# Moving the softplus add and the key tables from GpSimd to VectorE in a selective-scan stage, and splitting the delta·u product

## The chip, the cores and the metric

One core of a Trainium2 chip runs the whole program. The time is the device time of one launch in microseconds. TensorE is called PE, VectorE DVE, ScalarE ACT, GpSimd POOL and SyncE SP.

## The reference

Sixty-four sequences of 64 tokens with 512 channels (4096 tokens) go through two blocks, all in f32:

```python
# block 1: x + selective_scan(per-sequence 64x64 mix of x)
x_dbl   = x @ x_proj_w.T                       # 128 + 2*16 columns
delta   = softplus(delta_r @ dt_proj_w.T + dt_proj_b)
h_t     = exp(delta_t * A) * h_{t-1} + (delta_t * u_t) * B_t     # 16 states per channel
y_t     = sum_n h_t * C_t + u_t * D
# block 2: x + ffn(attention(x)) ; its keys are projected, rms-normed, rotated
k = rms(x @ Wk.T, k_norm_scale);  k = k1*cos - k2*sin | k2*cos + k1*sin
```

The attention reads a paged cache in a window of 256, and the feed-forward runs on the half of the tokens that a router picks.

## The kernel before, in words

The kernel has two stages that follow each other. The first (`scan_block`) computes block 1 and the q, k, v rows of block 2; the second (`attention_ffn_block`) does the rest. The change touches the first only.

Channels lie on the 128 partitions (4 chunks of 128), tokens on the free axis. The work runs in 32 quarters, numbered s = 4t + q; a quarter covers 2 of the 4 channel chunks for 256 tokens, in 8 steps k = 0..7 of 4 states each. A quarter's step k is:

- ACT writes the decays exp(delta·A) of 4 states into PSUM (L481, four instructions);
- DVE multiplies delta·u by B (`times_b`, L776, 128x1024) and runs the recurrence over it (L812, 128x1024);
- POOL multiplies the states by C in place (L432, 128x1024), once the scan of that step has ended;
- PE sums the products in PSUM (L942).

Each engine executes its own list in the order written; semaphores count what is done. `hid` and `dbu` have four buffers (RING), the decays have two.

Around these eight steps hang smaller jobs. They run ahead of the scan or behind it, by their own group number g: groups of 128 tokens, 32 in all. Ahead of it: ACT turns the dt projection into delta. `add_bias` (L521, L522, step 5) writes relu(z) to `delta` and |z| to `sp_a`, four instructions each; `softplus_exp` (L529, step 0) and `softplus_ln` (L534, step 3) of the next quarter turn |z| into ln(1+exp(-|z|)); then POOL adds it to `delta` (`step`, L393, after step 4). DVE multiplies delta by u for two chunks at once (`prepare`, L785, 128x512, into PSUM) ahead of the scan of step 7, for the next quarter.

Behind it, from quarter 3 on: ACT copies q and k, v out of PSUM (L541 at the end of a quarter, L550 in step 1) and squares them, DVE sums the squares (L797, step 3), POOL builds the two key tables (`key_tables`, L398, after step 5) and, after step 6, does the rest of the rms norm and the rotation of the keys (L378 to L419). The first quarters of the list (t = -2 and t = -1) have no scan: there DVE works out block indices (L682 to L724) and the cosine and sine tables, while ACT and PE fill delta and u of the first tile.

Two orders matter here. On DVE, in step 7:

```python
if k == 7 and parts.next_scan:
    prepare(*after)
if k < 7 and parts.scan:
    times_b(t, h, q, k + 1)
```

and the scan after it, then `times_b(*after, 0)`. On POOL, L432 stands first in each step, and `weights`, `step`, `key_tables` and `rms`/`keys` follow it in steps 1, 4, 5 and 6.

Of the kernel before, what the change touches and what calls it, by code (L numbers as in the profile page):

```python
# [81 lines left out]
def scan_block(nc, A, S, W):  # L82
# [4 lines left out]
    with ExitStack() as ctx:  # L87
# [7 lines left out]
        decay = [psum[:, 2 * i:2 * i + 2, :].rearrange("p b t -> p (b t)") for i in range(2)]  # L95
        du = psum[:, 4, 0:2 * SUB].rearrange("p (c t) -> p c t", c=2)
        y = [psum[:, 5 + i, :] for i in range(2)]
# [23 lines left out]
        bcg = [sb(f"bcg{i}", [32, GRP]) for i in range(2)]  # L121
        sp_a = [sb(f"sp_a{i}", [P, NCH, GRP]) for i in range(2)]

# [241 lines left out]
        def _(pool):  # L365
# [29 lines left out]
            def key_tables(g):  # L395
                wait(pool, pool_k, 5 * g)
                for out, table, i in ((k_cos, cos, 0), (k_sin, sin, 1)):
                    pool.tensor_tensor(  # L398
                        out[:].rearrange("p (a f) -> p a f", a=2),
                        table[:, bass.ds(g * HALF, HALF)].unsqueeze(1).to_broadcast([P, 2, HALF]),  # L400
                        one_ks[:, i, :].rearrange("p (a f) -> p a f", a=2), ALU.mult).then_inc(pool_kt, 1)

            def keys(g, p):

                k = 5 * g
                pool.wait_ge(pool_kt, 2 * (g + 1))
                pool.wait_ge(pool_rs, g + 1)
# [14 lines left out]
            def quarter(t, h, q, parts):  # L422
# [3 lines left out]
                for k in range(8):  # L426
# [32 lines left out]
        def _(act):  # L459
            def quarter(t, h, q, parts):  # L460
# [35 lines left out]
                def take_u():  # L496
                    g = s + 5
                    act.wait_ge(pe_u, g + 1)
                    wait(act, dve_du, 4 * t + 2 * (q // 3))
                    wait(act, pe_res, 8 * t + 4 * (q // 3))  # L500
                    k = (q + 1) % 4
# [10 lines left out]
                def add_bias():  # L512
                    g = s + 5
                    act.wait_ge(pe_z, g + 1)
                    p, k, to = (q + 1) % 2, (q + 1) % 4, delta[h if q == 3 else 1 - h]
                    wait(act, pool_dl, g - 1)
                    wait(act, dve_du, 4 * t + 2 * (q // 3))
                    wait(act, act_exp, 32 * t + 16 * (q // 3))
# [12 lines left out]
                def softplus_ln():  # L531
                    g = s + 4
                    act.wait_ge(act_sp, 2 * g + 1)
                    nc.scalar.activation(sp_a[q % 2][:], sp_a[q % 2][:], ACT.Ln, bias=1.0).then_inc(act_sp, 1)  # L534

# [93 lines left out]
        def _(dve):  # L629
# [125 lines left out]
            def scales():  # L755
# [22 lines left out]

            def prepare(t, h, q):

                if q % 2 == 0:
                    dve.wait_ge(pool_dl, 4 * t + q + 2)
                wait(dve, dve_dbu, 8 * (4 * t + q))
                at, c = SUB * (q // 2), 2 * (q % 2)
                nc.vector.tensor_tensor(du, delta[h][:, c:c + 2, at:at + SUB], u[h][:, c:c + 2, at:at + SUB], ALU.mult  # L785
                                        ).then_inc(dve_du, 1)

            def quarter(t, h, q, parts):
                s = 4 * t + q

                def key_squares():

                    g = s - 3
                    dve.wait_ge(act_q, g + 1)
                    dve.wait_ge(act_kv, g + 1)
# [1003 lines left out]
```

## Time and profile before

| | us |
|---|---|
| median of 3 runs | 2102.5 (2097.93 to 2105.85) |
| the profiled execution | 2105.85, of it span 2103.8 |
| busy: PE, DVE, ACT, POOL | 1926.3, 1483.0, 1205.8, 1241.1 |
| busy in 300 to 400 us of the span: PE, DVE, ACT, POOL | 95.4, 100.0, 72.8, 92.1 |

The busy time of an engine over the whole span is a mean over two stages with different limits. The scan stage ends at about 1015 us; after it DVE is busy half of the time and PE nearly all of it. A stage is read from its own stretch.

### The profile page before, as it was taken

What the parts mean: (1) busy time and instruction counts of PE and PEld (TensorE: products, weight loads), DVE (VectorE), ACT (ScalarE), POOL (GpSimd) and SP (SyncE); (2) the same over time, 40 slices, a digit from 0 to 9 for tenths busy, and PEclk for the clock granted to TensorE, in tenths of its full rate; (3) what the DMA queues carried; (4) which work ended last, traced back from release to release, by engine and by line L of the source; (5) the groups of instructions that cost most, each with busy time, mean ns of one, the idle gap of its engine ahead of it and who ended that gap; (6) DMA issues with size and microseconds to landing.
All of it is one profiled execution on the core that took longest, in us unless ns stands there. A gap on an engine that the chain in (4) does not pass through costs nothing.

```text
span 2103.8 us, 33046 instructions
## 1 busy us (share of the span) xinstructions
PE 1926.3 (92%) x9664; PEld 1332.7 (63%) x9664; DVE 1483.0 (70%) x2568; ACT 1205.8 (57%) x3306; POOL 1241.1 (59%) x1258
## 2 busy tenths in 40 slices
PE   4779999999999999888399999999999999999999
PEld 3667777777677777664156756657566575665755
DVE  6699999999999999995277645555455554554412
ACT  2667777777777777554266645545455464554512
POOL 2378999999899998887677733443334433430000
PEclk8799999999999999999699999999999999999999
DMA  3422332333333322321686433342333323321011
GB/s 126 181 101 89 122 122 108 118 128 132 134 133 132 120 108 103 115 81 44 177 246 187 124 90 101 90 111 77 89 101 85 109 80 89 102 81 39 14 54 48
DMA packets 149525, 225.65 MB, mean 107 GB/s; under 512 B 49859, under 2 KB 109254, under 8 KB 144002
## 3 DMA queue, kind: packets, MB, share of 16 engines
q1 hardware_dynamic: 116306, 161.94, 22.4%
q0 software_dynamic: 31744, 61.07, 10.4%
q8 instruction: 63, 1.03, 0.2%
q10 hardware_dynamic: 1328, 0.91, 0.1%
q14 instruction: 84, 0.69, 0.1%
HBM read 211.44 MB, written 40.51 MB: 120 GB/s over the span
## 4 chain that ended last, share of the span: by engine, by line
PE 44%; POOL 2%; issue 2%; DMA 1%; DVE 1%; ACT 1%; POOLq 0%; DVEq 0%; ACTq 0%
PE attn_psum L1614 11%; PE attn_psum L1628 11%; PE attn_psum L1580 5%; PE attn_psum L1566 4%; PE attn_psum L1553 4%; PE attn_psum L1546 4%; PE attn_psum L1537 2%; PE attn_psum L1644 2%; PE attn_psum L1593 1%; POOL kv L1218 1%; DMA kv<-in_kv_rows,old_now 1%; POOL kv L1210 1%; PE attn_psum L1527 1%; DMA kv<-kv_scratch,new_now 0%; ACT xh L1299 0%
## 5 line engine op out<-in xcount | busy, mean ns | idle before, releaser
L432 POOL TENSOR_TENSOR hid<-hid,bc 128x1024 f32<-128x1024 f32 x256 | 611.9, 2404 | 78.2 <-DVE hid L812 77.3
L812 DVE TENSOR_TENSOR_SCAN hid<-scan_psum,dbu 128x1024 f32<-128x1024 f32 x256 | 580.9, 2269 | 6.9 <-ACT scan_psum L481 6.9
L942 PE MATMUL scan_psum<-hid,ident 128*128 128x256 f32 x2048 | 522.4, 386 | 62.2 <-POOL hid L432 61.9
L942 PEld LDWEIGHTS scan_psum<-hid,ident 128*128 128x128 f32 x2048 | 379.1, 191 | 228.9 <-issue 105.8
L481 ACT ACTIVATE scan_psum<-delta,neg_a 128x252 f32<-128x252 f32 x1024 | 424.8, 471 | 45.6 <-DVE hid L812 43.8
L1406 DVE CUSTOM_DVE_ANT_0 prob<-attn_psum,mask 128x336 f32<-128x336 f32 x256 | 120.5, 505 | 389.5 <-PE attn_psum L1546 389.2
L776 DVE TENSOR_TENSOR dbu<-scan_psum,bc 128x1024 f32<-128x1024 f32 x256 | 302.7, 1191 | 0.1
L1267 ACT COPY p_t<-attn_psum 112x384 f32<-112x384 f32 x256 | 121.3, 483 | 298.0 <-PE attn_psum L1553 298.0
L907 PE MATMUL scan_psum<-w_qkv,x 128*128 128x512 f32 x512 | 262.5, 598 | 8.0 <-ACT sq L542 2.4
L1628 PE MATMUL attn_psum<-w,ffn_hid 128*128 128x512 f32 x512 | 239.0, 596 | 9.5 <-DVE y_sb L1458 9.5
L1614 PE MATMUL attn_psum<-xs_in,w 128*128 128x256 f32 x1024 | 237.9, 387 | 0.6 <-ACT th L1300 0.5
L1210 POOL DMA_INDIRECT kv<-in_kv_rows,old_now x192 | 184.0, 958 | 87.8 <-POOL new_now L1206 48.8
L1218 POOL DMA_INDIRECT kv<-kv_scratch,new_now x192 | 195.2, 1017 | 63.0 <-issue 57.9
L1614 PEld LDWEIGHTS attn_psum<-xs_in,w 128*128 128x128 f32 x1024 | 194.4, 195 | 28.0 <-ACT th L1300 1.1
L1204 POOL COPY old_now<-idx_old 112x3 int32 (+1 forms) x64 | 16.2, 254 | 305.7 <-PE attn_psum L1566 305.6
L1261 ACT ACTIVATE prob<-prob,ntop 128x336 f32<-128x336 f32 x256 | 147.7, 591 | 4.6 <-DVE ntop L1406 4.6
L1251 ACT COPY k_t<-attn_psum 128x336 f32<-128x336 f32 x128 | 57.1, 446 | 148.6 <-PE attn_psum L1537 148.4
L1628 PEld LDWEIGHTS attn_psum<-w,ffn_hid 128*128 128x128 f32 x512 | 89.0, 190 | 83.9 <-issue 71.7
L1553 PE MATMUL attn_psum<-ident,prob 128*112 128x128 f32 x768 | 127.6, 281 | 0.0
L907 PEld LDWEIGHTS scan_psum<-w_qkv,x 128*128 128x128 f32 x512 | 95.5, 191 | 36.9 <-issue 20.6
L1580 PE MATMUL attn_psum<-w_o,o_t 128*128 128x512 f32 x256 | 118.3, 605 | 0.0
L1553 PEld LDWEIGHTS attn_psum<-ident,prob 128*112 128x112 f32 x768 | 88.9, 137 | 44.6 <-issue 33.2
(175 smaller groups left out, 2658.5 us busy)
## 6 DMA issues: line engine op xcount, KB each, us to landing
bc<-bc_scratch SPq DMA_DIRECT2D x32, 2048.0 KB, 7.2
q_scratch<-qg SPq DMA_DIRECT2D x32, 260.0 KB, 2.1
q_in<-q_scratch SPq DMA_DIRECT2D x32, 260.0 KB, 3.1
x_pair<-in_x_pairs SPq DMA_DIRECT2D x32, 256.0 KB, 2.7
xt<-in_x_tp SPq DMA_DIRECT2D x16, 512.0 KB, 8.5
x_scratch<-x SPq DMA_DIRECT2D x16, 512.0 KB, 2.9
kv_scratch<-kvg SPq DMA_DIRECT2D x32, 256.0 KB, 2.0
w<-in_w SPq DMA_DIRECT2D x8, 1024.0 KB
```

The lines of the kernel that those rows point to most:

```text
L432: pool.tensor_tensor(hid[:, r, :, :], hid[:, r, :, :], bc[q // 2][:, 4 * j:4 * j + 4, 1, :], ALU.mult).then_inc(pool_hc, 1)
L481: ex = nc.scalar.activation(decay[k % 2][:, SUB * i:SUB * i + SUB].rearrange("p (b t) -> p b t", t=T)[:, :, 1:T], delta[h][:, c, at:at + S ...
L776: nc.vector.tensor_tensor(dbu[:, k % RING, :, :], du[:, c % 2, :].unsqueeze(1).to_broadcast([P, 4, SUB]), bc[q // 2][:, 4 * j:4 * j + 4, 0 ...
L812: nc.vector.tensor_tensor_scan(hid[:, k % RING, :, :].rearrange("p n t -> p (n t)"), decay[k % 2], dbu[:, k % RING, :, :].rearrange("p n t ...
L907: mm = nc.tensor.matmul(pro, x1[b][:, j, at:at + GRP], w_qkv[:, j, D * i:D * i + D], start=(j == 0), stop=(j == NCH - 1))
L942: mm = nc.tensor.matmul(yc, ident[:], hid[:, k % RING, i, :], start=False, stop=(k % 4 == 3 and i == 3))
L1210: pool.indirect_dma_start(kv[s][:, c, :], None, A["kv_rows"], bass.IndirectOffsetOnAxis(ap=old_now[s][:, c:c + 1], axis=0)).then_inc(ld_ol ...
L1218: pool.indirect_dma_start(kv[s][:, c, :], None, S["kv_new"], bass.IndirectOffsetOnAxis(ap=new_now[s][:, c:c + 1], axis=0), bounds_check=NT ...
L1553: mm = nc.tensor.transpose(p_bank(m, u)[:, P * c:P * c + P], prob[u % 4][:, KC * c:KC * c + KC], ident[:])
L1580: mm = nc.tensor.matmul(a_bank, o_t[:, c, :], w_o[:, c, :], start=(c == 0), stop=(c == 3))
L1614: mm = nc.tensor.matmul(h_bank(t, s)[:, FT * i:FT * i + FT], w1[:, c, P * f:P * f + P], xs_in[:, c, :], start=(c == 0), stop=(c == NCH - 1))
L1628: mm = nc.tensor.matmul(y_bank(t, tt), ffn_hid[:, f, P * tt:P * tt + P], w2[:, f, :], start=(f == 0), stop=(f == NF - 1))
```

## The change

Five edits, all in the scan stage:

1. `add_bias` no longer writes relu(z) and |z|, eight instructions; it writes z once, four instructions (ACT, Identity), into a new tile `zg`. |z| is taken by one 128x512 instruction at the start of `softplus_exp`.
2. POOL's `step` is gone. DVE does relu and add in one instruction, max(z, 0) + sp_a, 128x512, in step 4 (`softplus`).
3. POOL's `key_tables` is gone. DVE does the two 128x64 products at the start of `key_squares`, in step 3.
4. `prepare` works on one chunk (128x256) and is called twice a quarter, in steps 2 and 6; `du` has one half of its PSUM bank for each parity.
5. In step 7 DVE's `times_b` of the next quarter stands ahead of the scan, where it stood behind it.

`zg` and `sp_a` now have one buffer each, so `add_bias` waits for DVE's softplus of the group before.

```diff
-            def step(t, h, q):
-                g = 4 * t + q + 4
-                pool.wait_ge(act_sp, 2 * (g + 1))
-                to = delta[1 - h][:, :, GRP * q:GRP * q + GRP]
-                pool.tensor_tensor(to, to, sp_a[q % 2][:], ALU.add).then_inc(pool_dl, 1)
...
                     if k == 1 and parts.gather:
                         weights(s + 6, q % 2)
-                    if k == 4 and parts.second:
-                        step(t, h, q)
-                    if k == 5 and parts.fourth:
-                        if isinstance(t, int) and s == 3:
-                            pool.wait_ge(rope_ok, 1)
-                        key_tables(s - 3)
...
+                    wait(act, dve_dl, g)
                     for c in range(NCH):
-                        z = pro[:, GRP * c:GRP * c + GRP]
-                        nc.scalar.activation(to[:, c, GRP * k:GRP * k + GRP], z, ACT.Relu, bias=dt_bias[:, c:c + 1])
-                        za = nc.scalar.activation(sp_a[p][:, c, :], z, ACT.Abs, bias=dt_bias[:, c:c + 1])
+                        za = nc.scalar.activation(zg[:, c, :], pro[:, GRP * c:GRP * c + GRP], ACT.Identity,
+                                                  bias=dt_bias[:, c:c + 1])
...
-                    nc.scalar.activation(sp_a[q % 2][:], sp_a[q % 2][:], ACT.Exp, scale=-1.0).then_inc(act_sp, 1)
+                    nc.scalar.activation(sp_a[:], zg[:], ACT.Abs).then_inc(act_sp, 1)
+                    act.wait_ge(act_sp, 3 * g + 1)
+                    nc.scalar.activation(sp_a[:], sp_a[:], ACT.Exp, scale=-1.0).then_inc(act_sp, 1)
...
+            def prepare(t, h, b, c):
+                n = 8 * t + 4 * b + c
+                if c == 0:
+                    dve.wait_ge(dve_dl, 4 * t + 2 * b + 2)
+                wait(dve, dve_dbu, 4 * (n - 1))
+                at = SUB * b
+                nc.vector.tensor_tensor(du[c % 2], delta[h][:, c, at:at + SUB], u[h][:, c, at:at + SUB], ALU.mult
                                         ).then_inc(dve_du, 1)
...
+                def softplus():
+                    g = s + 4
+                    dve.wait_ge(act_sp, 3 * (g + 1))
+                    wait(dve, act_exp, 32 * t)
+                    nc.vector.scalar_tensor_tensor(delta[1 - h][:, :, GRP * q:GRP * q + GRP], zg[:], 0.0, sp_a[:],
+                                                   ALU.max, ALU.add).then_inc(dve_dl, 1)
...
                 for k in range(8):
                     if k == 3 and parts.fourth:
                         key_squares()
-                    if k == 7 and parts.next_scan:
-                        prepare(*after)
+                    if k == 4 and parts.second:
+                        softplus()
+                    if k == 2 and parts.scan:
+                        prepare(t, h, q // 2, 2 * (q % 2) + 1)
+                    if k == 6 and parts.next_scan:
+                        prepare(after[0], after[1], after[2] // 2, 2 * (after[2] % 2))
                     if k < 7 and parts.scan:
                         times_b(t, h, q, k + 1)
+                    if k == 7 and parts.next_scan:
+                        times_b(*after, 0)
```

The first place is DVE from the scan of step 1 to that of step 4, in a quarter of the middle. Before (L812 is the scan, L776 is `times_b`, L797 the sum of squares):

```order
L812 SCALAR_TENSOR_TENSOR hid<-scan_psum,dbu 128x1024
L776 TENSOR_TENSOR dbu<-scan_psum,bc 128x1024
L812 SCALAR_TENSOR_TENSOR hid<-scan_psum,dbu 128x1024
L797 TENSOR_REDUCE n_ss<-sq 128x12
L776 TENSOR_TENSOR dbu<-scan_psum,bc 128x1024
L812 SCALAR_TENSOR_TENSOR hid<-scan_psum,dbu 128x1024
L776 TENSOR_TENSOR dbu<-scan_psum,bc 128x1024
L812 SCALAR_TENSOR_TENSOR hid<-scan_psum,dbu 128x1024
```

The same place in the changed kernel, where the scan is L810, `times_b` L754, `prepare` L764, the key tables L782 and softplus L774:

```order
L810 SCALAR_TENSOR_TENSOR hid<-scan_psum,dbu 128x1024
L764 TENSOR_TENSOR scan_psum<-delta,u 128x256
L754 TENSOR_TENSOR dbu<-scan_psum,bc 128x1024
L810 SCALAR_TENSOR_TENSOR hid<-scan_psum,dbu 128x1024
L782 TENSOR_TENSOR k_cos<-cos,one_ks 128x64
L782 TENSOR_TENSOR k_sin<-sin,one_ks 128x64
L789 TENSOR_REDUCE n_ss<-sq 128x12
L754 TENSOR_TENSOR dbu<-scan_psum,bc 128x1024
L810 SCALAR_TENSOR_TENSOR hid<-scan_psum,dbu 128x1024
L774 SCALAR_TENSOR_TENSOR delta<-zg,sp_a 128x4x128
L754 TENSOR_TENSOR dbu<-scan_psum,bc 128x1024
L810 SCALAR_TENSOR_TENSOR hid<-scan_psum,dbu 128x1024
```

Four instructions have come in between these scans, and each stands right behind a scan.

The second place is DVE at the end of a quarter, from the scan of step 5 to that of the next quarter's step 0. Before (L785 is `prepare`):

```order
L812 SCALAR_TENSOR_TENSOR hid<-scan_psum,dbu 128x1024
L776 TENSOR_TENSOR dbu<-scan_psum,bc 128x1024
L812 SCALAR_TENSOR_TENSOR hid<-scan_psum,dbu 128x1024
L785 TENSOR_TENSOR scan_psum<-delta,u 128x512
L812 SCALAR_TENSOR_TENSOR hid<-scan_psum,dbu 128x1024
L776 TENSOR_TENSOR dbu<-scan_psum,bc 128x1024 x2
L812 SCALAR_TENSOR_TENSOR hid<-scan_psum,dbu 128x1024
```

And in the changed kernel:

```order
L810 SCALAR_TENSOR_TENSOR hid<-scan_psum,dbu 128x1024
L764 TENSOR_TENSOR scan_psum<-delta,u 128x256
L754 TENSOR_TENSOR dbu<-scan_psum,bc 128x1024
L810 SCALAR_TENSOR_TENSOR hid<-scan_psum,dbu 128x1024
L754 TENSOR_TENSOR dbu<-scan_psum,bc 128x1024
L810 SCALAR_TENSOR_TENSOR hid<-scan_psum,dbu 128x1024
L754 TENSOR_TENSOR dbu<-scan_psum,bc 128x1024
L810 SCALAR_TENSOR_TENSOR hid<-scan_psum,dbu 128x1024
```

The product has moved one scan earlier and is half as wide, and the two scans around the quarter's end have one `times_b` between them instead of two.

The third place is POOL from the gather of step 1 to the key work of step 6. Before (L369 and L371 are the weight gather, L393 is `step`, L398 the key tables, L378 the first instruction of `rms`):

```order
L369 COPY w_now<-w_idx 128x1
L371 DMA w_rows<-in_w_cond,w_now 128x64
L432 TENSOR_TENSOR hid<-hid,bc 128x1024 x3
L393 TENSOR_TENSOR delta<-delta,sp_a 128x4x128
L432 TENSOR_TENSOR hid<-hid,bc 128x1024
L398 TENSOR_TENSOR k_cos<-cos,one_ks 128x64
L398 TENSOR_TENSOR k_sin<-sin,one_ks 128x64
L432 TENSOR_TENSOR hid<-hid,bc 128x1024
L378 TENSOR_TENSOR n_r<-n_r 128x12
```

And in the changed kernel, with the multiplication by C at L417:

```order
L370 COPY w_now<-w_idx 128x1
L372 DMA w_rows<-in_w_cond,w_now 128x64
L417 TENSOR_TENSOR hid<-hid,bc 128x1024 x5
L379 TENSOR_TENSOR n_r<-n_r 128x12
L381 TENSOR_TENSOR n_r<-n_r,n_mh 128x12
```

POOL's list has lost three instructions a quarter between these multiplications; the key work behind step 6 stands as it did.

## Rows read from the trace of the kernel before

**Rows 1.** Busy time by stretch: stretch, length, PE, PEld, DVE, ACT, POOL, clock, DMA, GB/s.

```profile
300.00:400.00 100.00, 95.42 (x423) 71.14 (x422) 100.00 (x66) 72.83 (x201) 92.13 (x88) 1.00 0.36 135
1100.00:2103.00 1003.00, 972.61 (x5386) 629.40 (x5383) 498.70 (x1701) 494.91 (x1356) 348.76 (x433) 0.99 0.32 89
```

**Rows 2.** DVE's waits from 130 to 980 us: total, times, longest.

```profile
DVE hid L812 <- ACT scan_psum L481: 1.6, 2, 1.0
```

**Rows 3.** Single lines on DVE: count, duration ns min/median/max, first and last start.

```profile
L812 DVE TENSOR_TENSOR_SCAN hid<-scan_psum,dbu x256: 2251/2268/2290, 84.8 to 973.7; 128x1024 f32<-128x1024 f32 x128
L776 DVE TENSOR_TENSOR dbu<-scan_psum,bc x256: 1185/1186/1225, 77.1 to 970.3; 128x1024 f32<-128x1024 f32 x128
L785 DVE TENSOR_TENSOR scan_psum<-delta,u x31: 661/662/686, 106.8 to 945.7; 128x512 f32<-128x512 f32 x31
```

**Rows 4.** DVE in time order, one quarter: start us, duration us, instruction.

```profile
494.35 2.27 DVE L812 TENSOR_TENSOR_SCAN hid<-scan_psum,dbu 128x1024 f32<-128x1024 f32 x1
...
501.57 2.27 DVE L812 TENSOR_TENSOR_SCAN hid<-scan_psum,dbu 128x1024 f32<-128x1024 f32 x1
...
504.88 2.27 DVE L812 TENSOR_TENSOR_SCAN hid<-scan_psum,dbu 128x1024 f32<-128x1024 f32 x1
...
515.68 2.27 DVE L812 TENSOR_TENSOR_SCAN hid<-scan_psum,dbu 128x1024 f32<-128x1024 f32 x1
...
522.30 2.27 DVE L812 TENSOR_TENSOR_SCAN hid<-scan_psum,dbu 128x1024 f32<-128x1024 f32 x1
524.50 0.66 DVE L785 TENSOR_TENSOR scan_psum<-delta,u 128x512 f32<-128x512 f32 x1
525.09 2.27 DVE L812 TENSOR_TENSOR_SCAN hid<-scan_psum,dbu 128x1024 f32<-128x1024 f32 x1
```

**Rows 5.** DVE lines of the second stage with two SBUF inputs, as in rows 3.

```profile
L1369 DVE TENSOR_TENSOR q_cos<-rope,one_qs x32: 214/218/271, 1024.3 to 1931.2; 128x64 f32<-128x64 f32 x32
L1381 DVE TENSOR_TENSOR q_rot<-q_n,q_sin x64: 409/419/465, 1025.3 to 1939.5; 128x256 f32<-128x256 f32 x64
L1445 DVE SCALAR_TENSOR_TENSOR th<-th,xh x64: 685/692/752, 1159.4 to 2067.9; 128x512 f32<-128x512 f32 x64
```

**Rows 6.** One meeting of DVE and POOL in the prologue, then DVE's line over all.

```profile
26.63 1.25 POOL L393 TENSOR_TENSOR delta<-delta,sp_a 128x512 f32<-128x512 f32 x1 [12.02 <-ACT sp_a L534]
26.66 1.50 DVE L682 SCALAR_TENSOR_TENSOR bc<-bc,x 128x257 f32<-128x257 f32 x1
...
L682 DVE SCALAR_TENSOR_TENSOR bc<-bc,x x24: 484/485/1504, 15.5 to 28.7; 128x257 f32<-128x257 f32 x24
```

**Rows 7.** Single lines on POOL, as in rows 3.

```profile
L432 POOL TENSOR_TENSOR hid<-hid,bc x256: 2342/2360/2732, 87.2 to 980.3; 128x1024 f32<-128x1024 f32 x128
L393 POOL TENSOR_TENSOR delta<-delta,sp_a x32: 1255/1270/1883, 26.6 to 857.7; 128x512 f32<-128x512 f32 x32
```

**Rows 8.** POOL in time order around a quarter's end.

```profile
503.60 6.99 POOL L432 TENSOR_TENSOR hid<-hid,bc 128x1024 f32<-128x1024 f32 x3
...
512.56 4.67 POOL L432 TENSOR_TENSOR hid<-hid,bc 128x1024 f32<-128x1024 f32 x2
518.03 2.36 POOL L432 TENSOR_TENSOR hid<-hid,bc 128x1024 f32<-128x1024 f32 x1 [0.80 <-DVE hid L812]
...
524.65 2.73 POOL L432 TENSOR_TENSOR hid<-hid,bc 128x1024 f32<-128x1024 f32 x1 [0.17 <-DVE hid L812]
...
531.56 2.35 POOL L432 TENSOR_TENSOR hid<-hid,bc 128x1024 f32<-128x1024 f32 x1
```

**Rows 9.** ACT in time order: at a quarter's end, then in the prologue.

```profile
498.78 1.66 ACT L481 ACTIVATE scan_psum<-delta,neg_a 128x252 f32<-128x252 f32 x4
...
501.43 1.64 ACT L481 ACTIVATE scan_psum<-delta,neg_a 128x252 f32<-128x252 f32 x4
...
51.56 0.37 ACT L521 ACTIVATE delta<-scan_psum,dt_bias 128x128 f32<-128x128 f32 x1 [2.17 <-PE scan_psum L891]
...
53.75 1.28 ACT L606 ACT_TABLE_LOAD   x1
```

More of the change, by code:

```diff
@@ L95, in scan_block @@
         decay = [psum[:, 2 * i:2 * i + 2, :].rearrange("p b t -> p (b t)") for i in range(2)]
-        du = psum[:, 4, 0:2 * SUB].rearrange("p (c t) -> p c t", c=2)
+        du = [psum[:, 4, SUB * i:SUB * i + SUB] for i in range(2)]
         y = [psum[:, 5 + i, :] for i in range(2)]
@@ L121, in scan_block @@
         bcg = [sb(f"bcg{i}", [32, GRP]) for i in range(2)]
-        sp_a = [sb(f"sp_a{i}", [P, NCH, GRP]) for i in range(2)]
+        zg = sb("zg", [P, NCH, GRP])
+        sp_a = sb("sp_a", [P, NCH, GRP])
         qg = [sb(f"qg{i}", [P, QW]) for i in range(2)]
@@ L386, in rms @@
                 pool.tensor_tensor(qg[p][:, D:QW], n_r2[:, G:G + H], n_r0[:, G:G + H], ALU.mult).then_inc(pool_qr, 1)
-            def step(t, h, q):
-                g = 4 * t + q + 4
-                pool.wait_ge(act_sp, 2 * (g + 1))
-                to = delta[1 - h][:, :, GRP * q:GRP * q + GRP]
-                pool.tensor_tensor(to, to, sp_a[q % 2][:], ALU.add).then_inc(pool_dl, 1)
[L395 to L401, printed above, removed]
             def keys(g, p):
                 k = 5 * g
-                pool.wait_ge(pool_kt, 2 * (g + 1))
                 pool.wait_ge(pool_rs, g + 1)
@@ L498, in take_u @@
                     act.wait_ge(pe_u, g + 1)
-                    wait(act, dve_du, 4 * t + 2 * (q // 3))
-                    wait(act, pe_res, 8 * t + 4 * (q // 3))
+                    free = 8 * t + 4 * (q // 3)
+                    wait(act, dve_du, free)
+                    wait(act, pe_res, free)
                     k = (q + 1) % 4
@@ L528, in softplus_exp @@
                     act.wait_ge(act_z, g + 1)
-                    nc.scalar.activation(sp_a[q % 2][:], sp_a[q % 2][:], ACT.Exp, scale=-1.0).then_inc(act_sp, 1)
+                    nc.scalar.activation(sp_a[:], zg[:], ACT.Abs).then_inc(act_sp, 1)
+                    act.wait_ge(act_sp, 3 * g + 1)
+                    nc.scalar.activation(sp_a[:], sp_a[:], ACT.Exp, scale=-1.0).then_inc(act_sp, 1)
                 def softplus_ln():
                     g = s + 4
-                    act.wait_ge(act_sp, 2 * g + 1)
-                    nc.scalar.activation(sp_a[q % 2][:], sp_a[q % 2][:], ACT.Ln, bias=1.0).then_inc(act_sp, 1)
+                    act.wait_ge(act_sp, 3 * g + 2)
+                    nc.scalar.activation(sp_a[:], sp_a[:], ACT.Ln, bias=1.0).then_inc(act_sp, 1)
                 def take_q():
@@ L772, in times_b @@
                     dve.wait_ge(ld_bc[q // 2][k // 2], 16 * (t + 1))
-                if k == 0:
-                    dve.wait_ge(dve_du, 4 * t + q + 1)
+                if j == 0:
+                    dve.wait_ge(dve_du, 8 * t + 4 * (q // 2) + c + 1)
                 wait(dve, dve_h, e + 1 - RING)
-                nc.vector.tensor_tensor(dbu[:, k % RING, :, :], du[:, c % 2, :].unsqueeze(1).to_broadcast([P, 4, SUB]),
+                nc.vector.tensor_tensor(dbu[:, k % RING, :, :], du[c % 2].unsqueeze(1).to_broadcast([P, 4, SUB]),
                                         bc[q // 2][:, 4 * j:4 * j + 4, 0, :], ALU.mult).then_inc(dve_dbu, 1)
[L779 to L785, printed above, removed]
+            def prepare(t, h, b, c):
[5 more added lines that the diff above has]
+                nc.vector.tensor_tensor(du[c % 2], delta[h][:, c, at:at + SUB], u[h][:, c, at:at + SUB], ALU.mult
                                         ).then_inc(dve_du, 1)
@@ L789, in quarter @@
                 s = 4 * t + q
+                def softplus():
[4 more added lines that the diff above has]
+                                                   ALU.max, ALU.add).then_inc(dve_dl, 1)
                 def key_squares():
                     g = s - 3
+                    wait(dve, pool_k, 5 * g)
+                    for out, table, i in ((k_cos, cos, 0), (k_sin, sin, 1)):
+                        nc.vector.tensor_tensor(
+                            out[:].rearrange("p (a f) -> p a f", a=2),
+                            table[:, bass.ds(g * HALF, HALF)].unsqueeze(1).to_broadcast([P, 2, HALF]),
+                            one_ks[:, i, :].rearrange("p (a f) -> p a f", a=2), ALU.mult)
                     dve.wait_ge(act_q, g + 1)
@@ L815, in quarter @@
                         ).then_inc(dve_h, 1)
-                    if k == 7 and parts.next_scan:
-                        times_b(*after, 0)
                 if isinstance(t, int) and t == -2:
```

12 lines of the change are left out of this document (4 added, 8 removed).

## The prediction

> **What bounds the kernel now.** I read the busy times by stretch first, because the change lies in one stage only. In a stretch of the scan stage DVE is busy all of the time (100.00 us of 100), POOL 92, PE 95 and ACT 73; after 1100 us the picture turns, PE is busy 972.61 us of 1003 and DVE half [rows 1]. So the mean over the whole span says little, and the page's chain that ended last, which only reaches back to about 1015 us, does not speak of this stage at all. The waits of DVE agree: from 130 to 980 us it waited 1.6 us in all [rows 2]. Then single lines: the scan takes 2251 to 2290 ns and `times_b` 1185 to 1225, whatever POOL does beside them [rows 3]. Last the time order of DVE: from the scan of step 6 at 494.35 to the same scan at 522.30 a quarter takes 27.95 us [rows 4]. Every DVE microsecond added to a quarter lengthens it; every microsecond taken from POOL or ACT does not shorten it.
>
> From start to start a DVE instruction costs some 0.075 us less than its duration: scan to follower 522.30 to 524.50, 2.20 us for 2.27; the product 0.59 for 0.66 [rows 4]. A scan and a `times_b` together take 504.88 - 501.57 = 3.31, so `times_b` takes 1.11.
>
> **The change part by part.**
>
> *Softplus on DVE.* One 128x512 instruction with two SBUF inputs. The nearest row is L1445, same kind and size, 692 ns [rows 5], so 0.617 us from start to start. It stands in quarters 0 to 27 of the scan: 28 x 0.617 = 17.3 us. (The four in the prologue fall where DVE waits.) Its inputs come from ACT's step 3, and DVE wants them one scan later, so no wait.
>
> *Key tables on DVE.* Two 128x64 products, L1369 218 ns [rows 5], 0.143 each; quarters 3 to 31: 29 x 2 x 0.143 = 8.3 us. The wait in front of them, for the keys of the group before, is over early: POOL's L432 that follows those keys starts at 503.60 [rows 8], 2 us after the scan of step 0, and the tables come after that of step 2.
>
> *The product in two halves.* L1381, 128x256, 419 ns [rows 5] gives 0.344 each, 0.69 for two against 0.59: 32 x 0.10 = 3.1 us. That `times_b` now stands ahead of the scan of step 7 moves DVE work past DVE work and costs nothing by itself.
>
> *What POOL and ACT lose.* POOL's L393 (1.27 us) and its two tables, and on ACT eight small instructions become four and one. Neither bounds the stage. Their worth is zero there, and I look at what they expose below.
>
> *The meeting of DVE and POOL.* This is the largest term. In the prologue POOL's L393 started at 26.63 and DVE's L682 at 26.66; L682 then took 1.50 us, where its median is 485 ns [rows 6]. Both read two SBUF tiles. POOL's instruction had 1.22 us to go, DVE lost 1.02: the rest of POOL's instruction less 0.20. It also goes the other way: L432 takes 2360 ns but 2732 at most, and L393 up to 1883 instead of 1270 [rows 7]; the 2.73 at 524.65 is the L432 that starts behind DVE's L785 of 524.50 [rows 4, 8]. The scan and `times_b` have one input in PSUM and never stretch. L785 has two in SBUF and yet takes 661 to 686 ns, all 31 times [rows 3]: it stands right behind the scan of step 6, at the moment when POOL, caught up, still waits for that scan to be signalled. POOL's L432 starts 2.35 us after its scan starts (515.68 to 518.03), DVE's follower 2.20 after. DVE goes first by 0.15 us if POOL is idle, and is held if POOL is behind.
>
> The Trainium skill, "SBUF — State Buffer", section "Who interferes with whom", has this as a rule: a VectorE instruction with two SBUF inputs and a GpSimd instruction that reads SBUF exclude each other, and the one that starts first keeps the shared pair for its whole length. By it the hold would be the full remainder, some 0.2 us more each time than I take from the row, 5.6 us more over 28 meetings; the trace agrees in kind (1.50 us for 0.485).
>
> So each of the five new or moved two-input instructions has to be laid against POOL. Count time from the start of the scan of step 6 (S6), all in us. DVE: S6 0, `times_b` 2.20, S7 3.31, `times_b` 5.51, S0 6.62, `times_b` 8.82, S1 9.93, and the half product of step 2 wants to start at 12.13. POOL: L432 for S6 at 2.35. From that L432 to the next, which waits behind the key work, it is 531.56 - 524.65 = 6.91, less the 0.38 that the first was held, 6.53 [rows 8]. So L432 for S7 at 8.88, for S0 at 8.88 + 2.33 = 11.21 (three in 6.99 [rows 8]), until 11.21 + 2.36 = 13.57. The half product meets it 1.44 before its end and loses 1.44 - 0.20 = 1.24. That holds wherever the quarter before had key work: quarters 4 to 31, 28 x 1.24 = 34.7 us. It is the same in each, since both lists are fixed and POOL catches up afterwards.
>
> The other four: S2 starts at 12.13 + 1.24 + 0.34 + 1.11 = 14.82, the tables at 17.02, while POOL is at its gather (two L432 apart by the gather: 503.60 + 6.99 to 512.56, 1.97 us). L432 for S1 ends near 16.2, so the next starts near 18.2: no meeting, or with the small copy only. The sum of squares takes what a quarter leaves over, 27.95 - 8 x 3.31 - 0.59 = 0.88; tables, sum and `times_b` put S3 at 19.3, softplus at 21.5. POOL's L432 for S2 ends at 20.6: 0.9 us earlier, DVE goes first. The product of step 6 comes at 28.7, and L432 for S4 ends at 27.9: DVE goes first. S6 of the next quarter is at 30.1, which is 27.95 + 0.62 + 0.29 + 0.10 + 1.24 = 30.2 to within rounding.
>
> *Does ACT still deliver?* The decays of step 0 start at 498.78 and are done at 500.44; their scan starts at 501.57 [rows 4, 9], 1.1 us to spare. The scan of step 0 now comes 0.25 us earlier against the step 4 on which PE and ACT hang (a 0.59 product gone, a 0.34 one come): 0.9 left. The decays of step 1 (501.43) get |z| in front of them, about 0.55 for one more 128x512, and have some 0.9 to spare. Tight, but covered.
>
> *The prologue.* The meeting of 26.66 goes with L393, on DVE's index work that PE waits for: 1.0 us. `add_bias` takes 53.75 - 51.56 = 2.2 us for eight instructions [rows 9]; four fewer save 1.0, twice on the path to the first scan (before the sine table, and before the first decays; the others lie under a DMA or under PE's work). Together -3.0.
>
> *Sum.* 17.3 + 8.3 + 3.1 + 34.7 - 3.0 = 60.4 us. On the profiled execution, 2105.85, that is 2166; on the median of 2102.5, 3.35 lower, 2163. I forecast 2163.
>
> The bounds of the unknown price, the hold: zero if POOL has ended or gives way, and a full L432 (2.36) more if DVE, once held, also loses the next turn to the L432 that stands ready. The meeting of rows 6 speaks for DVE getting the next turn: L682 ended at 28.16, 0.28 after L393, which was its first chance.
>
> **The rivals.**
>
> *A: no hold.* If a product that writes PSUM is not held, or POOL's key work is over sooner than I lay it, the step 2 product costs nothing: 2163 - 35 = 2128. For it: L785 was never held. Against: it was never placed where POOL is behind, and it held POOL by 0.38.
>
> *B: DVE loses its turn, or softplus meets POOL too.* Either gives up to 28 x 2.3 = 64 more, 2227; half of it, if the margins of 0.9 us shift only in some quarters, 2195. For it: the margins are small. Against: softplus waiting makes POOL catch up.
>
> *C: ACT becomes late.* Were the decays of steps 0 or 1 late by 0.5 us in each of 28 quarters, 14 more, 2177.
>
> *D, the other side: DVE's steady work is slowed by POOL today.* If 55 us less POOL work (32 x 1.27 and 64 tables) sped up scan and `times_b`, the added work would be paid: 512 instructions a tenth of a microsecond faster would give 51 back, and with no hold that gives 2163 - 35 - 51 = 2077; it decides from 0.12 us each on. Against: the scan's least and greatest duration lie 39 ns apart, first ones without POOL beside them included [rows 3]. The most that can be had is the 17 ns between its median and its least.
>
> **How the numbers follow.** The forecast with its own range 2150 to 2178 has 0.60 (C lies within it), A 0.17, B 0.18, D 0.05. The range that should hold 8 in 10 takes in A's value and half of B: 2124 to 2200. A measurement of this kernel tells 0.5%, 10.5 us, from no change. Slower by over that is all of the forecast, A and B: 0.95; within it 0.03, faster 0.02, both from D.
>
> **What would show it.** Right: the quarter from scan to scan of step 6 grows from 27.95 to about 30.2; the half product has two sizes, about 0.4 us in step 6 and about 1.65 in step 2; softplus near 0.69, the tables near 0.22; DVE still 100 of 100 busy, POOL's share down to some 80; the second stage unchanged. Wrong: a half product with one size (A); softplus or a product above 2 us (B); a line of waits of DVE for ACT of more than some 10 us (C); a shorter scan or `times_b` (D).

## The result, and the profile after

The changed kernel takes 2161.84 us (median of 6 runs, 2154.86 to 2167.11), the kernel before 2103.97 beside it: a ratio of 1.0271, 95% interval 1.0252 to 1.0289, or 58 us more. The forecast was 2163 us. The profiled execution took 2162.24 us, of it span 2160.4; that is 56.6 us more span than before.

Busy time by stretch in the changed kernel, with the columns of [rows 1]:

```profile
300.00:400.00 100.00, 90.66 (x397) 66.58 (x396) 100.00 (x74) 68.24 (x182) 79.32 (x63) 1.00 0.29 105
1100.00:2103.00 1003.00, 972.43 (x5560) 630.73 (x5560) 525.70 (x1836) 519.25 (x1433) 393.64 (x485) 0.99 0.35 99
```

DVE is still busy all of the time in the scan stage; it now puts 74 instructions into 100 us where it had 66, and PE, ACT and POOL (79 for 92) are all less busy than before. The second stage is as it was. The waits of DVE from 130 to 1040 us:

```profile
DVE k_cos L782 <- POOL kvg L404: 4.5, 1, 4.5
DVE hid L810 <- ACT scan_psum L460: 0.8, 1, 0.8
```

The first comes after the last scan, the second is the only wait for the decays. So the loss is no idle time. It stands inside the durations (single lines; count, ns min/median/max, first and last start):

```profile
L810 DVE TENSOR_TENSOR_SCAN hid<-scan_psum,dbu x256: 2255/2272/2291, 79.3 to 1029.6; 128x1024 f32<-128x1024 f32 x128
L754 DVE TENSOR_TENSOR dbu<-scan_psum,bc x256: 1189/1195/1225, 73.1 to 1026.3; 128x1024 f32<-128x1024 f32 x128
L764 DVE TENSOR_TENSOR scan_psum<-delta,u x64: 397/404/1708, 72.5 to 1010.3; 128x256 f32<-128x256 f32 x64
L774 DVE SCALAR_TENSOR_TENSOR delta<-zg,sp_a x32: 656/658/710, 29.6 to 900.7; 128x512 f32<-128x512 f32 x32
L782 DVE TENSOR_TENSOR k_cos<-cos,one_ks x32: 192/192/2351, 171.8 to 1056.9; 128x64 f32<-128x64 f32 x32
```

Scan and `times_b` are nearly what they were, 4 and 9 ns longer in the median [rows 3]. The half product has a median of 404 ns and a maximum of 1708. Where the long ones are, the time order of one quarter shows; DVE first, the scan of step 6 of the quarter before, then from the scan of step 1:

```profile
486.76 2.27 DVE L810 TENSOR_TENSOR_SCAN hid<-scan_psum,dbu 128x1024 f32<-128x1024 f32 x1
...
496.70 2.27 DVE L810 TENSOR_TENSOR_SCAN hid<-scan_psum,dbu 128x1024 f32<-128x1024 f32 x1
498.90 1.69 DVE L764 TENSOR_TENSOR scan_psum<-delta,u 128x256 f32<-128x256 f32 x1
500.50 1.21 DVE L754 TENSOR_TENSOR dbu<-scan_psum,bc 128x1024 f32<-128x1024 f32 x1
...
503.83 0.19 DVE L782 TENSOR_TENSOR k_cos<-cos,one_ks 128x64 f32<-128x64 f32 x1
503.95 0.21 DVE L782 TENSOR_TENSOR k_sin<-sin,one_ks 128x64 f32<-128x64 f32 x1
504.08 0.94 DVE L789 TENSOR_REDUCE n_ss<-sq 128x12 f32<-128x768 f32 x1
...
508.27 0.66 DVE L774 SCALAR_TENSOR_TENSOR delta<-zg,sp_a 128x512 f32<-128x512 f32 x1
508.86 1.21 DVE L754 TENSOR_TENSOR dbu<-scan_psum,bc 128x1024 f32<-128x1024 f32 x1
...
515.50 0.40 DVE L764 TENSOR_TENSOR scan_psum<-delta,u 128x256 f32<-128x256 f32 x1
515.82 1.21 DVE L754 TENSOR_TENSOR dbu<-scan_psum,bc 128x1024 f32<-128x1024 f32 x1
516.95 2.27 DVE L810 TENSOR_TENSOR_SCAN hid<-scan_psum,dbu 128x1024 f32<-128x1024 f32 x1
...
547.13 2.27 DVE L810 TENSOR_TENSOR_SCAN hid<-scan_psum,dbu 128x1024 f32<-128x1024 f32 x1
```

and POOL beside it, three multiplications together and then the second of them by itself:

```profile
495.63 7.17 POOL L417 TENSOR_TENSOR hid<-hid,bc 128x1024 f32<-128x1024 f32 x3
...
497.94 2.35 POOL L417 TENSOR_TENSOR hid<-hid,bc 128x1024 f32<-128x1024 f32 x1
```

The product of step 2 wants to run at 498.90. POOL, late from its key work, started three multiplications in a row at 495.63; the second begins at 497.94 and ends at 500.29, 1.39 after the product's start. The product ends at 500.59, the one in step 6 of the same size takes 0.40, so it was held 1.29 us (1.28 from start to start). POOL in turn waited for it: its three took 7.17 us where they took 6.99 before [rows 8]. Tables, softplus and the product of step 6 are not held. The quarter, from one scan of step 6 to the next, is 547.13 - 516.95 = 30.18 us, for 27.95 [rows 4].

Over the stage the profile gives, in us:

| term | forecast | measured |
|---|---|---|
| softplus, 28 times | 17.3 | 16.5 (508.27 to 508.86, 0.59 each) |
| tables, 29 times | 8.3 | 7.3 (503.83 to 504.08, 0.25 the pair) |
| two halves for one whole, 32 times | 3.1 | 1.6 (2 x 0.32 for 0.59) |
| product of step 2 held, 28 times | 34.7 | 34.8 (26 at 1.28, one at 1.10, one at 0.41) |
| prologue, to the first scan | -3.0 | -5.5 (first scan at 79.3 for 84.8) |
| after the last scan | 0 | +0.7 |

From first to last scan it is 950.3 us for 888.9, 61.4 more; the four terms make 60.2 of it, and most of the rest is the scans and `times_b`, which are a few ns longer each. 61.4 - 5.5 + 0.7 is the 56.6 of the span.

### The profile page after: what moved, and what is told of

It reads as the page before. It is cut to its first block, busy times and chain, and to the rows that moved or that the text cites. A ratio compares the mean times of both kernels' runs of the same rounds, so it can differ in the third digit from the quotient of the medians.

```text
span 2160.4 us, 33041 instructions
## 1 busy us (share of the span) xinstructions
PE 1944.0 (90%) x9664; PEld 1344.5 (62%) x9664; DVE 1547.9 (72%) x2697; ACT 1199.8 (56%) x3210; POOL 1196.5 (55%) x1162
## 4 chain that ended last, share of the span: by engine, by line
PE 43%; issue 2%; POOL 2%; DMA 2%; DVE 1%; ACT 1%; DVEq 0%; POOLq 0%; ACTq 0%
PE attn_psum L1610 11%; PE attn_psum L1624 10%; PE attn_psum L1576 5%; PE attn_psum L1562 4%; PE attn_psum L1549 4%; PE attn_psum L1542 4%; PE attn_psum L1533 2%; PE attn_psum L1640 2%; PE attn_psum L1589 1%; DMA kv<-in_kv_rows,old_now 1%; POOL kv L1214 1%; POOL kv L1206 1%; PE attn_psum L1523 1%; DMA kv<-kv_scratch,new_now 0%; ACT xh L1295 0%
## 5 line engine op out<-in xcount | busy, mean ns | idle before, releaser
L417 POOL TENSOR_TENSOR hid<-hid,bc 128x1024 f32<-128x1024 f32 x256 | 620.6, 2434 | 192.9 <-DVE hid L810 192.3
L938 PE MATMUL scan_psum<-hid,ident 128*128 128x256 f32 x2048 | 540.1, 394 | 108.9 <-POOL hid L417 108.9
L810 DVE TENSOR_TENSOR_SCAN hid<-scan_psum,dbu 128x1024 f32<-128x1024 f32 x256 | 581.7, 2273 | 4.7 <-ACT scan_psum L460 4.6
L938 PEld LDWEIGHTS scan_psum<-hid,ident 128*128 128x128 f32 x2048 | 383.9, 194 | 286.6 <-POOL hid L417 143.8
L754 DVE TENSOR_TENSOR dbu<-scan_psum,bc 128x1024 f32<-128x1024 f32 x256 | 307.2, 1200 | 0.1
L1200 POOL COPY old_now<-idx_old 112x3 int32 (+1 forms) x64 | 20.7, 323 | 299.9 <-PE attn_psum L1562 299.8
L1562 PE MATMUL attn_psum<-p_t,kv 112*64 112x128 f32 x1536 | 113.4, 282 | 0.0
```

The costliest lines, as they stand in the source:

```text
L417: pool.tensor_tensor(hid[:, r, :, :], hid[:, r, :, :], bc[q // 2][:, 4 * j:4 * j + 4, 1, :], ALU.mult).then_inc(pool_hc, 1)
L754: nc.vector.tensor_tensor(dbu[:, k % RING, :, :], du[c % 2].unsqueeze(1).to_broadcast([P, 4, SUB]), bc[q // 2][:, 4 * j:4 * j + 4, 0, :], ...
L810: nc.vector.tensor_tensor_scan(hid[:, k % RING, :, :].rearrange("p n t -> p (n t)"), decay[k % 2], dbu[:, k % RING, :, :].rearrange("p n t ...
L938: mm = nc.tensor.matmul(yc, ident[:], hid[:, k % RING, i, :], start=False, stop=(k % 4 == 3 and i == 3))
```

## The experiments

All are compared with the kernel before on the same chip: 2101.19 us for the first four, 2102.36 for the other three.

**The split alone.** The kernel before with the product in two halves and DVE's order of the changed kernel; softplus and tables stay on POOL.

```diff
-                    if k == 7 and parts.next_scan:
-                        prepare(*after)
+                    if k == 2 and parts.scan:
+                        prepare(t, h, q // 2, 2 * (q % 2) + 1)
+                    if k == 6 and parts.next_scan:
+                        prepare(after[0], after[1], after[2] // 2, 2 * (after[2] % 2))
                     if k < 7 and parts.scan:
                         times_b(t, h, q, k + 1)
+                    if k == 7 and parts.next_scan:
+                        times_b(*after, 0)
```

> The kernel before with one part of the change alone: the product of delta and u in two halves, in steps 2 and 6, and the times_b of the next quarter ahead of the scan of step 7. Softplus and key tables stay on POOL. Theory H (the half product of step 2 is held until POOL's multiplication of the scan of step 0 ends): the hold does not need the new DVE work, so it is here too, 28 x about 1.25 = 35 us; the halves cost 1.6 to 3.1; in step 6 POOL is in its softplus add, whose last 0.4 us the product meets, some 0.2 x 28 = 6. Together +43 to +44: about 2147, and step 2 products of 1.6 to 1.7 us. Rival N (the products only stretch in company of the new DVE instructions, or the hold is a fixed cost of something else in the changed kernel): +2 to +3, about 2107, all products near 0.40 us.

Measured: 2153.48 us, ratio 1.0258 (1.0233 to 1.0283). The split brings 52 us without one instruction moved between engines. Its products, DVE's L786, with POOL's L432 and L393 around one of step 6 and around the longest:

```profile
494.98 1.73 DVE L786 TENSOR_TENSOR scan_psum<-delta,u 128x256 f32<-128x256 f32 x1
...
509.91 1.27 POOL L393 TENSOR_TENSOR delta<-delta,sp_a 128x512 f32<-128x512 f32 x1
510.74 0.72 DVE L786 TENSOR_TENSOR scan_psum<-delta,u 128x256 f32<-128x256 f32 x1
...
562.95 6.97 POOL L432 TENSOR_TENSOR hid<-hid,bc 128x1024 f32<-128x1024 f32 x3
568.73 5.01 DVE L786 TENSOR_TENSOR scan_psum<-delta,u 128x256 f32<-128x256 f32 x1
569.89 1.25 POOL L393 TENSOR_TENSOR delta<-delta,sp_a 128x512 f32<-128x512 f32 x1
571.11 2.34 POOL L432 TENSOR_TENSOR hid<-hid,bc 128x1024 f32<-128x1024 f32 x1
```

Rival N falls: the hold of step 2 is there, 1.32 us. The step 6 product is held 0.32 by the last 0.44 of L393, more than the 0.2 expected, some 3 us more over 27 quarters. And one product took 5.01 us: it met a multiplication and then lost two turns to POOL instructions that stood ready. It ends at 573.74, 0.29 after the third POOL instruction ends. That is rival B of the forecast, once in 64 products; with its 4.6 us and the 3 of step 6 the expected sum becomes 51. In the traces the scans, from first to last, take 49.7 us more than before (82.0 to 1020.6); the waits of 1.6 us for ACT [rows 2] are gone from it.

**The product whole again, in the changed kernel.**

```diff
-                    if k == 2 and parts.scan:
-                        prepare(t, h, q // 2, 2 * (q % 2) + 1)
-                    if k == 6 and parts.next_scan:
-                        prepare(after[0], after[1], after[2] // 2, 2 * (after[2] % 2))
+                    if k == 7 and parts.next_scan:
+                        prepare(*after)
```

(and `times_b` of the next quarter behind the scan of step 7, as before the change)

> The changed kernel with the product put back: 128x512, once a quarter, right behind the scan of step 6, and the times_b of the next quarter behind the scan of step 7. Softplus and key tables stay on DVE. Theory H: the hold of 34.8 us and the 1.6 us of the halving go, about 2126, still 22 us above the kernel before, which is the plain length of softplus and tables (16.5 + 7.3) and the products less the prologue's gain. Rival N (POOL's relief or the added DVE work carries the whole loss): at or near 2162.

Measured: 2123.85 us, ratio 1.0118 (1.0091 to 1.0146). The line of its product and of its scan:

```profile
L762 DVE TENSOR_TENSOR scan_psum<-delta,u x32: 670/674/720, 71.7 to 965.0; 128x512 f32<-128x512 f32 x32
L804 DVE TENSOR_TENSOR_SCAN hid<-scan_psum,dbu x256: 2261/2280/2328, 78.5 to 993.3; 128x1024 f32<-128x1024 f32 x128
```

No product is held, and of the 58 us over the kernel before 22.7 are left: 35 are gone, where 36.4 were expected. From first to last scan the trace has 914.8 us, 25.9 more than before. Softplus and tables as plain work make 23.8 of it, on an engine that has no spare time. Nearly all of the rest is that `k_cos` now meets the last 0.17 us of a multiplication and is held for some 0.06:

```profile
L780 DVE TENSOR_TENSOR k_cos<-cos,one_ks x29: 202/250/278, 170.4 to 978.9; 128x64 f32<-128x64 f32 x29
```

The first scan comes 6.3 us earlier than before, which takes part of it back.

**Two lines swapped in step 2.**

```diff
-                    if k == 2 and parts.scan:
-                        prepare(t, h, q // 2, 2 * (q % 2) + 1)
                     if k == 6 and parts.next_scan:
                         prepare(after[0], after[1], after[2] // 2, 2 * (after[2] % 2))
                     if k < 7 and parts.scan:
                         times_b(t, h, q, k + 1)
+                    if k == 2 and parts.scan:
+                        prepare(t, h, q // 2, 2 * (q % 2) + 1)
```

> The changed kernel with two lines swapped: in step 2 the half product stands behind times_b instead of ahead of it, nothing else. Theory H by its time table: the product then wants to start 1.11 us later, 0.33 us before the end of POOL's multiplication, and is held for 0.1 to 0.2 us instead of 1.28: 28 x 1.1 = 31 us less, about 2131; step 2 products near 0.5 to 0.6 us. Rival F (a fixed price of a product in step 2, for example a wait for PE or a bank): unchanged, 2162.

Measured: 2135.36 us, ratio 1.0166 (1.0141 to 1.0190): 34 us over the kernel before instead of 58, so 24 us won by an order alone (23.3 from first to last scan). In a quarter of the middle, with POOL's second multiplication of three, and in the first quarter, where POOL has no key work:

```profile
491.71 2.34 POOL L417 TENSOR_TENSOR hid<-hid,bc 128x1024 f32<-128x1024 f32 x1
493.77 0.57 DVE L764 TENSOR_TENSOR scan_psum<-delta,u 128x256 f32<-128x256 f32 x1
...
84.84 2.37 POOL L417 TENSOR_TENSOR hid<-hid,bc 128x1024 f32<-128x1024 f32 x1 [0.87 <-DVE hid L810]
85.79 1.71 DVE L764 TENSOR_TENSOR scan_psum<-delta,u 128x256 f32<-128x256 f32 x1
```

In the middle POOL's second multiplication ends at 491.71 + 2.34 = 494.05, 0.28 after the product's start, and the product is held 0.17. In quarters 0 to 3 it is the other way round: POOL is caught up and has begun its multiplication when the product arrives 0.95 us later, so it is held 1.3 us, four times, and once more at 582.96 behind a turn of the loop. I had left these out; four times 1.3 and once 1.1 more than expected make 6.3 us, and 31 expected less 6.3 is the 24 won.

**One input instead of two.** The product of step 2 multiplies delta by a constant, so the odd chunks lack u.

```diff
+                if one:
+                    nc.vector.tensor_scalar(du[c % 2], delta[h][:, c, at:at + SUB], 1.0, None, ALU.mult
+                                            ).then_inc(dve_du, 1)
+                    return
```

> The changed kernel with the half product of step 2 reading one SBUF tile instead of two: delta times the constant 1 in place of delta times u, so the output lacks the factor u in the odd channel chunks. Place, size and destination are as they were. Theory H in the form that the second SBUF input is what meets POOL: no stretch, 28 x 1.28 less, about 2127, step 2 instructions below 0.41 us. Rival W (the write to PSUM, or any DVE instruction at this place, is what waits): step 2 instructions of 1.6 us and 2162.

Measured: 2125.97 us, ratio 1.0124 (1.0097 to 1.0151). All 32 of these instructions and, for its first start, the scan:

```profile
L765 DVE TENSOR_SCALAR scan_psum<-delta x32: 406/418/449, 86.9 to 977.8; 128x256 f32<-128x256 f32 x32
L814 DVE TENSOR_TENSOR_SCAN hid<-scan_psum,dbu x256: 2272/2290/2322, 81.4 to 995.8; 128x1024 f32<-128x1024 f32 x128
```

The same place, size and destination, and no hold: it is the second input in SBUF that meets POOL, not the write. The instruction is also of another kind, TENSOR_SCALAR for TENSOR_TENSOR, but that is not what frees it: `times_b` is a TENSOR_TENSOR with one input in PSUM, and its 256 take 1225 ns at most. The Trainium skill's rule ("SBUF — State Buffer", section "Who interferes with whom") says just that of a VectorE instruction with two SBUF inputs, and this pair of kernels agrees: 1.68 us with two, at most 0.45 with one.

**The product in step 1.**

```diff
-                    if k == 2 and parts.scan:
+                    if k == 1 and parts.scan:
                         prepare(t, h, q // 2, 2 * (q % 2) + 1)
```

> The changed kernel with the half product of step 2 moved to the front of step 1, one scan earlier. By the time table DVE wants it at 8.82 us after the scan of step 6, when POOL's last key instruction has 0.06 to 0.08 us to go and POOL's multiplication for the scan of step 7 stands ready behind it. Theory H with DVE next in turn: held 0 to 0.1 us, in place of 1.28, so about 2127, products near 0.45 us. Theory H with POOL next in turn (as once in the split kernel, where one product took 5.01 us and lay across two POOL instructions that were ready): held a whole multiplication, about 2.3 us, so about 2190, products near 2.7 us. If the hold had nothing to do with POOL's list: 2162, products of 1.68.

Measured: 2147.91 us, ratio 1.0220 (1.0190 to 1.0250). None of the numbers came. A common quarter, and one of the last:

```profile
573.11 0.72 POOL L404 TENSOR_TENSOR kvg<-k_par,k_rot 128x256 f32<-128x256 f32 x1
573.73 0.41 DVE L764 TENSOR_TENSOR scan_psum<-delta,u 128x256 f32<-128x256 f32 x1
573.79 2.55 POOL L417 TENSOR_TENSOR hid<-hid,bc 128x1024 f32<-128x1024 f32 x1
...
835.43 9.53 POOL L417 TENSOR_TENSOR hid<-hid,bc 128x1024 f32<-128x1024 f32 x4
842.34 0.38 DVE L782 TENSOR_TENSOR k_cos<-cos,one_ks 128x64 f32<-128x64 f32 x1
842.64 2.40 DVE L782 TENSOR_TENSOR k_sin<-sin,one_ks 128x64 f32<-128x64 f32 x1
```

The product is free, as the first case said: it goes 0.06 us ahead of POOL's multiplication, which is stretched to 2.55. But the hold has moved. DVE is now early and POOL 0.2 us late from that stretch, and the key tables of step 3 come while POOL is still in its third multiplication: `k_cos` is held 0.17 us in most quarters. From quarter 26 on POOL has no weight gather between its multiplications, four stand in a row, and `k_sin` is held 2.2 us, a whole one, four times. Three products are long too (2.16, 1.93 and 1.41 us, each behind a wait for ACT of 0.4 to 1.2). These make 4.1 + 8.8 + 4.3 = 17 of the 21 us by which it misses 2127; 2.3 us more are the waits themselves, and the median is of two runs.

**Softplus on ACT alone.** To part the prologue from the stage: nothing new on DVE, less on POOL and ACT.

```diff
-                        nc.scalar.activation(to[:, c, GRP * k:GRP * k + GRP], z, ACT.Relu, bias=dt_bias[:, c:c + 1])
-                        za = nc.scalar.activation(sp_a[p][:, c, :], z, ACT.Abs, bias=dt_bias[:, c:c + 1])
+                        za = nc.scalar.activation(sp_a[:, c, :], pro[:, GRP * c:GRP * c + GRP], ACT.Exp,
+                                                  bias=dt_bias[:, c:c + 1])
...
-                    nc.scalar.activation(sp_a[q % 2][:], sp_a[q % 2][:], ACT.Ln, bias=1.0).then_inc(act_sp, 1)
+                    nc.scalar.activation(delta[1 - h][:, :, GRP * q:GRP * q + GRP], sp_a[:], ACT.Ln, bias=1.0
+                                         ).then_inc(act_sp, 1)
...
-                    if k == 4 and parts.second:
-                        step(t, h, q)
```

> The kernel before with softplus as ln(1 + exp(z)) on ACT alone: four Exp from PSUM with the bias, one Ln into delta; no add anywhere, so POOL loses its softplus add (1.27 us a quarter) and ACT four small instructions and one Exp, and DVE gets nothing. It parts the prologue from the scan stage. If only DVE bounds the scan stage, the quarter stays at 27.95 us and all that is won is the prologue's share, 5 to 7 us (the first scan of the changed kernel starts 5.5 us earlier): about 2096. If POOL's or ACT's load bore on the quarter, it is shorter than 27.9 and the time below 2085.

Measured: 2099.32 us, ratio 0.9982 (0.9963 to 1.0000).

```profile
300.00:400.00 100.00, 94.33 (x440) 72.61 (x439) 100.00 (x65) 67.04 (x184) 88.18 (x77) 1.00 0.37 138
```

POOL has lost 4 us in 100 and ACT 6, DVE stays at 100 and the quarter at 27.95. The relief of POOL and ACT, which the change brings too, is worth nothing in the stage; what is won, 3 us, is at the edge of what can be told. In the trace the prologue's share is there as expected: the first scan starts at 78.5 for 84.8, and from first to last scan it is 889.7 us for 888.9. The medians show only half of it. This kernel takes exp of z itself and so leaves out the guard against a large z that exp(-|z|) gave.

**The sums of squares on ACT as well.**

```diff
+                    for i in range(lo, hi):
+                        src = qg[p][:, HD * i:HD * i + HD] if i < H else k_raw[:, i - H, :]
+                        n = G + i if i < H else i - H
+                        ss = nc.scalar.activation(sq[:, n, :], src, ACT.Square, accum_out=n_ss[:, n:n + 1])
...
-                    nc.vector.reduce_sum(n_ss[:], sq[:], AX.X).then_inc(dve_ss, 1)
```

> The kernel of the direct softplus, with the sums of squares taken from DVE as well: ACT squares head by head (12 instructions of 64 columns with an accumulated sum, from the copies of q and k in SBUF, in steps 0, 1, 2 and 4) and DVE's 128x768 sum is gone. If DVE alone bounds the stage, the quarter falls by the 0.85 us of that sum, 28 to 29 times: 24.6 us below the direct kernel, about 2071. If ACT's decays become late (12 instructions of some 0.35 us are 4.2 us more a quarter, less the 1.0 us of the two squares that go), DVE waits for ACT show and less is won, 2080 to 2105.

Measured: 2076.75 us, ratio 0.9878 (0.9857 to 0.9899), faster than both kernels. Its stretch, and one of ACT's new groups there (count, busy, mean ns):

```profile
300.00:400.00 100.00, 97.74 (x454) 75.17 (x453) 100.00 (x64) 78.41 (x278) 90.56 (x76) 1.00 0.37 137
L537 ACT ACTIVATE sq<-qg 128x64 f32<-128x64 f32 x29 | 7.1, 250 | 0.1
L537 ACT ACTIVATION_READ_ACCUMULATOR sq<-qg 128x1 f32 x29 | 5.6, 193 | 0.0
```

One instruction of 0.85 us less on DVE, ten more activations on ACT, twelve of them now with an accumulator read behind, and the quarter is 27.10 us, 0.85 shorter. It came 6 us short of 2071. The kernel that it builds on had itself come out 3 us above its 2096; against that kernel 22.6 us are won where 24.6 were expected. In the traces the scans, from first to last, take 865.9 us for 889.7, 23.8 less, with waits for ACT of 3.1 us for 2.1, and the first scan starts 2.9 us later, at 81.4 for 78.5. PE is at 97.7 of 100 now, so the next microsecond taken from DVE may no longer count in full; that was not tried.

## Why the prediction was right, and where it missed

- *DVE bounds the stage, and added work is added time.* Right: 100.00 of 100 busy in every kernel here, and the stage follows DVE's list: from first to last scan 25.9 us more with softplus and tables, 0.8 more when only POOL and ACT are relieved, 23.8 less than that when DVE is.
- *The prices of the new instructions.* Each a little high, 28.7 us in sum for 25.4. Softplus takes 658 ns, where the neighbour of the second stage took 692 [rows 5].
- *The meeting with POOL.* Right in mechanism, place and count: 34.7 forecast, 34.8 in the profile. Swapping two lines takes most of it away, one input takes all of it, the split alone brings it. The time table laid down by hand, product at 12.13 and POOL free at 13.57, reads in the trace 498.90 and 500.29, 12.14 and 13.53 after the scan of step 6 at 486.76. That the size agrees to 0.1 us is in part luck. The deduction of 0.20 that I took from the prologue is 0.11 in the stage (1.28 held of 1.39; 0.17 held of 0.28; 2.16 held of 2.27 for the `k_cos` at 1036.35), and POOL had 1.39 to go where I had laid 1.44: each hold is 0.04 us longer than the 1.24 forecast. Two of the 28 were shorter (1.10 and 0.41). The two differences cancel.
- *The other new instructions are not held.* Right for all quarters of the changed kernel. That it hangs on where POOL is, the kernels with the whole product (`k_cos` held 0.06) and with the product in step 1 (0.17, and `k_sin` 2.2) show.
- *ACT still delivers.* Right, 0.8 us of waiting from 130 us on.
- *The prologue.* The term that was mis-sized: -3.0 forecast, -5.5 measured. The two causes named are there, and the rest is PE, which I had taken as fixed. Before and after, the projection and the last index product on PE, then the clock of the projection's and of the index product's stretch in either kernel, and last the same two products in the kernel of the split alone:

```profile
65.17 2.08 PE L891 MATMUL scan_psum<-drg,w_dt 128*128 128x128 f32 x8 [0.50 <-ACT bcg L510]
67.04 8.56 PE L857 MATMUL scan_psum<-hid,bc 128*112 128x192 f32 x42
...
65.10:67.00 1.90, 1.83 (x8) 1.84 (x9) 0.00 (x0) 0.01 (x1) 0.00 (x0) 0.50 0.24 45
67.00:75.70 8.70, 8.70 (x47) 8.60 (x46) 0.07 (x1) 7.54 (x15) 0.66 (x1) 0.81 0.82 323
```

```profile
63.16 1.16 PE L887 MATMUL scan_psum<-drg,w_dt 128*128 128x128 f32 x8 [0.50 <-ACT bcg L490]
64.16 6.99 PE L853 MATMUL scan_psum<-hid,bc 128*112 128x192 f32 x42
...
63.10:64.10 1.00, 0.94 (x8) 0.94 (x9) 0.00 (x0) 0.01 (x1) 0.00 (x0) 1.00 0.06 12
64.00:71.20 7.20, 7.20 (x47) 7.20 (x47) 0.09 (x2) 6.67 (x12) 0.00 (x0) 1.00 0.93 347
```

```profile
64.89 1.16 PE L894 MATMUL scan_psum<-drg,w_dt 128*128 128x128 f32 x8 [0.50 <-ACT bcg L510]
65.89 6.99 PE L860 MATMUL scan_psum<-hid,bc 128*112 128x192 f32 x42
```

  The granted clock was 0.50 (the lower level, 1.2 GHz) and then 0.81 in the mean before, and 1.00 (2.4 GHz) in both after, and the two are 0.92 and 1.57 us shorter: 2.5 us, the whole miss. It is not a constant of the change. The kernel of the split alone has softplus as it was and PE's work as before, and yet its two products take 1.16 and 6.99 us, and its first scan starts at 82.0 for 84.8. The kernels with the whole product and with one input have the same prologue on DVE, ACT and POOL, and their first scans start at 78.5 and 81.4. What sets the clock in the prologue stays open.
- *The rivals.* A would have needed products that are not held; B happened, but in other kernels, and rarely; C falls with the 0.8 us of waiting; D falls with the scan at 2272 ns for 2268 and `times_b` at 1195 for 1186, though POOL does 13 us less in 100.

## What to carry to other kernels

When an engine is busy 100 of 100 in a stage, price what you give it in full, and what you take from its neighbours at nothing. Before moving an instruction with two SBUF inputs on VectorE, lay its start against GpSimd's list: the free moment here was right behind the scan that GpSimd itself waited for (DVE goes 0.15 us ahead), and it was free only while GpSimd was not late. One unlucky place cost more here (35 us) than all the work that was moved (24), and the loss shows as a duration, not as a wait, so look at the maximum of a line beside its median.

## What the runs showed of the hardware

- A held VectorE instruction is longer by what GpSimd's instruction still has to go, less 0.11 us, whatever the remainder: 1.28 of 1.39, 0.32 of 0.44, 0.17 of 0.28, 0.06 of 0.17, 2.16 of 2.27. Then it usually goes ahead of a GpSimd instruction that stands ready: the product of step 2 did 28 times of 28 in the changed kernel. Not always: in the split kernel it lost two turns in a row (5.01 us for 0.40), and in the step 1 kernel `k_cos` got its turn and `k_sin`, right behind it, did not (2.40 us). What decides the turn stays open.
- GpSimd pays as well: multiplications of 2.36 us took up to 2.73 behind the 128x512 softplus and 2.55 behind a 128x256 product.
- A hold changes who meets whom later. In the changed kernel the 1.28 us of the product put DVE behind POOL, and the tables were not held. With the product in step 1 `k_cos` met the last 0.28 us of a multiplication, with the product whole the last 0.17. With the one-input product some 0.1 us was left and `k_cos` takes 213 ns in the median, so a hold elsewhere is not the only thing that keeps the tables free.
